# Eight layers on one core: the first feed-forward, recurrent and token-expansion stages rebuilt

## The diff under test

Feed-forward: the rows are transposed unnormalised, a product with the centring matrix takes the mean out of the weights, and the scale 1/deviation is applied when the result is added. The three bf16 parts of the bias rows are split as 128 x 9 columns by GpSimd during the attention before, and turned to rows by nine small products. Recurrent stage: ScalarE normalises the rows, GpSimd scales the patches, ScalarE's copy of the chosen matrix takes the context's scale, and measuring comes one step later. GpSimd's mask work moves from the recurrent stage to the routing stage, and one cast to ScalarE in the expansion. Expansion: all four tiles go through each step together, and spreading uses 32-row strips of a pair matrix. The context is loaded in 4 pieces instead of 8.

```diff
 def sum_products(pe, part):
     if part == 0:
...
+        pe.wait_ge(sem("biases_split"), 1)
+        for c in range(9):
+            nc.tensor.matmul(bias_spot(c), bias_parts[:, :, c], identb[:], start=True, stop=True)
 def ffn0_vector(dve):
-    def norm_b(b, k): ... norm(row32[:, k % 2, :], b)
     def add(b, k):
-        nc.vector.tensor_tensor(x_all[:, b, :], x_all[:, b, :], ps[:, 2 + k % 2, 0:128], ALU.add)
+        nc.vector.scalar_tensor_tensor(x_all[:, b, :], ps[:, 2 + k, 0:128], inv_all[:, b:b + 1],
+                                       x_all[:, b, :], ALU.mult, ALU.add)
-    steps(dve, B, [(0, norm_b), (3, add)])
+    steps(dve, B, [(3, add), (4, lambda b, k: measure(dve, after("added"), b))])
 def ffn0_scalar(act):
+    act.wait_ge(sem("wc_ready"), 1)
+    nc.scalar.activation(rowT2[:], ps[:, 5, 0:128], ACT.Copy)
+    for c, n in ((0, 4), (4, 4), (8, 1)):
+        nc.scalar.activation(bias_rows[:, 128 * c:128 * (c + n)], bias_spot(c, n), ACT.Copy)
+    act.wait_ge(sem("wc_centred"), 1)
+    nc.scalar.activation(wc[:], ps[:, 6, 0:128], ACT.Copy)
     steps(act, B, [(1, take_rows(act))])
 def ffn0_tensor(pe):
+    nc.tensor.matmul(ps[:, 6, 0:128], centre[:], rowT2[:], start=True, stop=True)
-    steps(pe, B, [(1, turn_rows(pe)), (2, multiply)])
+    steps(pe, B, [(1, turn_x(pe)), (2, multiply)])
 def depool_vector(dve):
-    def norm_b(b, k): ... norm(row32[:, k % 2, :], b)
-        nc.vector.scalar_tensor_tensor(patch[:, k % 2, :], ctx_all[:, b, 0:D], ctx_inv[:, bass.ts(b, 1)],
-                                       g_init[:], ALU.mult, ALU.mult)
 def depool_scalar(act):
-        nc.scalar.activation(spread[:, k % 2, :], ps[:, 6, 0:128], ACT.Copy)
+        nc.scalar.activation(spread[:, k % 2, :], ps[:, 6, 0:128], ACT.Copy, scale=ctx_inv[:, b:b + 1])
+    def norm_b(b, k):
+        nc.scalar.activation(row32[:, k % 2, :], x_all[:, b, :], ACT.Identity,
+                             bias=shift_all[:, b:b + 1], scale=inv_all[:, b:b + 1])
-    steps(act, B, [(0, spread_lens), (4, take_matrix), (4, take_rows(act))])
+    steps(act, B, [(0, spread_lens), (3, norm_b), (4, take_matrix), (4, take_rows(act))])
+def depool_gpsimd(pool):
+    def take_patch(b, k):
+        wait_reuse(pool, after("used"), b, 2)
+        nc.gpsimd.tensor_tensor(patch[:, k % 2, :], ctx_all[:, b, 0:D], g_init[:], ALU.mult)
+    steps(pool, B, [(3, take_patch)])
 def expand_tensor(pe):
-    for T in range(TILES): (transpose, 4 + 4 products, transpose of pick, then)
-        for half in range(2):
-            nc.tensor.matmul(ps[:, 4 + half, :], rowT2[:], probs[:, 1, 512 * half:512 * half + 512])
+    (8 transposes of pick_pair, 4 of the rows)
+    for c in range(4):
+        nc.tensor.matmul(ps[:, c, :], w1_l1[:, 128 * c:128 * c + 128], x1_rowsT (128 x 512))
+    for c in range(4):
+        pe.wait_ge(sem("ex_gelu"), c + 1)
+        for T in range(TILES):
+            nc.tensor.matmul(ps[:, 4 + T, 0:128], hidden[:, c, 128 * T:128 * T + 128], w2_l1[:, c, :])
+    for T in range(TILES):
+        for o in range(2):
+            for j in range(4):
+                strip = slice(32 * j, 32 * j + 32)
+                nc.tensor.matmul(ps[:, 4 * (T % 2) + j, 128 * o:128 * o + 128],
+                                 pairT[strip, o, 128 * T:128 * T + 128], x1_tiles[strip, T, :])
 def expand_vector(dve): (normalise, add and weigh all four tiles in one operation each; then)
+    for T in range(TILES):
+        V.tensor_tensor(part, part, ps[:, 4 * (T % 2):4 * (T % 2) + 4, 0:256], ALU.add)
+        if T: measure_tile(T - 1)
-X_PARTS, CTX_PARTS = 4, 8
+X_PARTS, CTX_PARTS = 4, 4
```

More of the change, by code:

```diff
@@ L398, in copy_rows @@
                     context_loaded(pool, b)
+                    if b == 28:
+                        split_biases(pool)
                 src = ctx_all[:, b, 0:D] if raw else qk_tiles[:, b, 128:256] if L == "L1" else kv_all[:, b, 0:D]
@@ L726, in build @@
         rw_row = sb("rw_row", [128, D])
-        pick_pair = kv_all[:, 16:20, :].rearrange("p a b -> p (a b)").rearrange("p (b n) -> p b n", b=B)
+        pick_pair = kv_all[:, 16:20, :].rearrange("p a b -> p (a b)").rearrange("p (o h n) -> p o h n", o=2, h=B // 2)
         qk_tiles = kv_all[:, 20:24, :]
@@ L769, in build @@
         scale2 = sb("scale2", [128, RING])
-        w_part = q_pad[:].rearrange("p k r -> p (k r)")[:, 0:1152]
         z_all = ctx_all[:, 16:32, :].rearrange("p a b -> p (a b)").rearrange("p (b d) -> p b d", b=B)
@@ L811, in take_rows, with bias_spot @@
             return stage
+        def bias_spot(c, n=1):
+            bank, at = ((0, 0), (0, 128), (0, 256), (0, 384), (4, 0), (4, 128), (4, 256), (4, 384), (5, 384))[c]
+            return ps[0:3, bank, at:at + 128 * n]
         def sum_products(pe, part):
@@ L825, in ffn0_vector @@
         def ffn0_vector(dve):
-            def norm_b(b, k):
-                wait_reuse(dve, after("turned"), b, 2)
-                norm(row32[:, k % 2, :], b).then_inc(sem("normed"), 1)
             def add(b, k):
                 dve.wait_ge(*after("used", b + 1))
[L832 to L836, removed]
-            steps(dve, B, [(0, norm_b), (3, add)])
+                nc.vector.scalar_tensor_tensor(x_all[:, b, :], ps[:, 2 + k, 0:128], inv_all[:, b:b + 1], x_all[:, b, :],
+                                               ALU.mult, ALU.add).then_inc(sem("added"), 1)
+            steps(dve, B, [(3, add), (4, lambda b, k: measure(dve, after("added"), b))])
             dve.wait_ge(sem("valid_counted"), 1)
-            nc.vector.tensor_scalar(k_scale[:, 1, :], ps[:, 4, 0:B], 0.5, 16 ** -0.5, ALU.is_gt, ALU.mult)
-            nc.vector.tensor_scalar(any_valid, ps[:, 4, 0:B], 0.5, None, ALU.is_gt)
+            nc.vector.tensor_scalar(k_scale[:, 1, :], ps[:, 7, 0:B], 0.5, 16 ** -0.5, ALU.is_gt, ALU.mult)
+            nc.vector.tensor_scalar(any_valid, ps[:, 7, 0:B], 0.5, None, ALU.is_gt)
         def ffn0_scalar(act):
+            act.wait_ge(sem("wc_ready"), 1)
+            nc.scalar.activation(rowT2[:], ps[:, 5, 0:128], ACT.Copy).then_inc(sem("wc_taken"), 1)
+            for c, n in ((0, 4), (4, 4), (8, 1)):
+                nc.scalar.activation(bias_rows[:, 128 * c:128 * (c + n)], bias_spot(c, n), ACT.Copy)
+            act.wait_ge(sem("wc_centred"), 1)
+            nc.scalar.activation(wc[:], ps[:, 6, 0:128], ACT.Copy).then_inc(sem("wc_taken"), 1)
             steps(act, B, [(1, take_rows(act))])
@@ L847, in multiply @@
                 pe.wait_ge(*after("rowT", b + 1))
-                wait_reuse(pe, after("added"), b, 2)
-                nc.tensor.matmul(ps[:, 2 + k % 2, 0:128], rowT[:, k % 2, :], wc[:], start=True,
+                wait_reuse(pe, after("added"), b, RING)
+                nc.tensor.matmul(ps[:, 2 + k, 0:128], rowT[:, k % 2, :], wc[:], start=True,
                                  stop=True).then_inc(sem("used"), 1)
+            pe.wait_ge(sem("wc_taken"), 1)
+            nc.tensor.matmul(ps[:, 6, 0:128], centre[:], rowT2[:], start=True, stop=True).then_inc(sem("wc_centred"), 1)
+            pe.wait_ge(sem("wc_taken"), 2)
             pe.wait_ge(sem("valid_ready"), 1)
-            nc.tensor.matmul(ps[:, 4, 0:B], ones[:], ik_f[:], start=True, stop=True).then_inc(sem("valid_counted"), 1)
-            pe.wait_ge(sem("wc_taken"), 1)
-            steps(pe, B, [(1, turn_rows(pe)), (2, multiply)])
+            nc.tensor.matmul(ps[:, 7, 0:B], ones[:], ik_f[:], start=True, stop=True).then_inc(sem("valid_counted"), 1)
+            steps(pe, B, [(1, turn_x(pe)), (2, multiply)])
         def depool_vector(dve):
[L862 to L866, removed]
-                nc.vector.scalar_tensor_tensor(patch[:, k % 2, :], ctx_all[:, b, 0:D], ctx_inv[:, bass.ts(b, 1)],
-                                               g_init[:], ALU.mult, ALU.mult).then_inc(sem("dp_patch"), 1)
+            nc.vector.scalar_tensor_tensor(shift_all[:], mean_all[:], -1.0, inv_all[:, 0:B], ALU.mult,
+                                           ALU.mult).then_inc(sem("dp_shift"), 1)
             def find(b, k):
@@ L896, in add @@
                                         ALU.add).then_inc(sem("added"), 1)
-                measure(dve, after("added"), b)
             def step(items):
                 in_turns(*([find(*items[1])] if 1 in items else []), *([choose(*items[3])] if 3 in items else []))
-                if 3 in items:
-                    norm_b(*items[3])
                 if 6 in items:
                     add(*items[6])
-            whole_steps(dve, B, 6, step)
+                if 7 in items:
+                    measure(dve, after("added"), items[7][0])
+            whole_steps(dve, B, 7, step)
         def depool_scalar(act):
@@ L915, in take_matrix @@
                 wait_reuse(act, after("used"), b, 2)
-                nc.scalar.activation(spread[:, k % 2, :], ps[:, 6, 0:128], ACT.Copy).then_inc(sem("dp_spread"), 1)
-            steps(act, B, [(0, spread_lens), (4, take_matrix), (4, take_rows(act))])
```

(136 more changed lines are left out.)

## The program it belongs to

```python
x = x + _L0_xattn_ref(ctx, _layernorm(x), b, seq_len)         # attention, 16 heads
# L0 feed-forward: eight linear experts without a function between, summed
mid = einsum('amh,ehn->aemn', _layernorm(x), w1); x = x + einsum('aemn,enh->amh', mid, w2)
# L1 recurrent part, on xn = _layernorm(x), context of 32 x 128 x 256
h = rmsnorm(xn, g_res) @ W_in.T + b_in
u = rmsnorm(ctx, g_init)[..., :128] * exp(-0.001)              # patches
s = scan(lambda l, r: (lA * rA, lU * rA + rU), (a, u))         # a = constant decay
x = x + h + s[clip(cumsum(boundary_mask) - 1, 0, plen - 1)]
# L1 feed-forward, on xn: 15 tokens of 128 are chosen in each batch row by a router
x1 = x_sel + attention(rmsnorm(x_sel, ln1))
x2 = x1 + gelu(rmsnorm(x1, ln2) @ w1) @ w2                     # 128 -> 512 -> 128
out = zeros.at[sel_idx].set(x2 * w_sel) ; x = x + out + xn * (1 - sel_mask)
```

## The kernel as it stood

| | |
|---|---|
| three runs, us | 1579.38, 1576.63, 1598.29 |
| profiled execution, us (span) | 1591.3 (1589.6) |
| granted TensorE clock, mean | 0.888 |
| busy share: TensorE, VectorE, ScalarE, GpSimd | 84%, 63%, 37%, 22% |
| normalisation L259 on VectorE, feed-forward stage | 32 x, mean 845 ns |
| normalisation L259 on VectorE, recurrent stage | 32 x, mean 341 ns |
| wait of L930's products for VectorE's L889, recurrent stage | 8.7 us in all |

### Its profile

One profiled execution on the slowest core, in us unless ns is written; L12 is line 12 of the kernel. 1 busy time (PEld: TensorE's weight loads), 2 busy tenths in 40 slices (PEclk: granted clock), 3 DMA queues, 4 the chain that ended last, 5 costly groups with the idle time before them and its releaser, 6 DMA issues. The chain is left out here.

```text
span 1589.6 us, 37183 instructions
## 1 busy us (share of the span) xinstructions
PE 1338.4 (84%) x13668; PEld 880.5 (55%) x13668; DVE 1005.3 (63%) x2955; ACT 593.8 (37%) x1306; POOL 346.0 (22%) x988
## 2 busy tenths in 40 slices
PE   3888866864955888799899888889999986999998
PEld 3777744643532677344465777533788863444443
DVE  5677658996443577599733688642677755555554
ACT  3666622333211566222234455654344440111111
POOL 1222253000030243000011332322455542000000
PEclk9999977886965699799899799965899996999999
DMA  9300000000000000000000000001000000000000
GB/s 278 94 2 3 3 1 1 1 1 1 1 1 0 2 3 3 1 1 1 1 1 1 2 3 2 2 0 39 17 3 3 3 2 1 7 7 13 7 7 13
DMA packets 25254, 21.13 MB, mean 13 GB/s; under 512 B 4783, under 2 KB 21499, under 8 KB 25086
## 3 DMA queue, kind: packets, MB, share of 16 engines
q1 hardware_dynamic: 24078, 18.68, 4.1%
q10 hardware_dynamic: 1008, 0.16, 0.1%
HBM read 16.75 MB, written 2.10 MB: 12 GB/s over the span
## 5 line engine op out<-in xcount | busy, mean ns | idle before, releaser
L311 DVE TENSOR_REDUCE neg_max<-ps 128x8 f32<-128x1024 f32 (+1 forms) x264 | 253.9, 962 | 172.5 <-PE ps L568 168.8
L557 PE MATMUL ps<-qTm,kT 32*128 32x512 f32 (+1 forms) x1056 | 250.6, 549 | 27.2 <-DVE neg_max L311 15.0
L568 PE MATMUL ps<-kT,qTm 32*128 32x128 f32 x3200 | 245.6, 290 | 0.9 <-issue 0.7
L568 PEld LDWEIGHTS ps<-kT,qTm 32*128 32x128 f32 x3200 | 221.5, 201 | 7.2 <-issue 4.6
L474 ACT ACTIVATE probs<-ps,bias_col 128x512 f32<-128x512 f32 (+1 forms) x192 | 159.3, 830 | 125.3 <-PE ps L576 125.3
L672 PE MATMUL ps<-probs,v_wide 128*32 128x128 f32 x3200 | 117.1, 279 | 32.5 <-DVE o_sb L350 27.8
L1704 PE MATMUL ps<-kv_all,ctx_all 128*128 128x512 f32 x256 | 134.1, 605 | 5.2 <-DVE kv_all L1618 5.2
L557 PEld LDWEIGHTS ps<-qTm,kT 32*128 32x128 f32 x1056 | 85.0, 189 | 88.1 <-issue 44.9
L1682 PE MATMUL ps<-q_all,ctx_all 128*128 128x512 f32 x256 | 132.3, 600 | 0.0
L1642 ACT ACTIVATE kv_all<-ps,b_col 128x512 f32<-128x512 f32 x64 | 44.0, 687 | 218.7 <-PE ps L1682 218.7
L1618 DVE TENSOR_SCALAR kv_all<-ps,b_col 128x512 f32<-128x512 f32 x64 | 48.0, 750 | 116.4 <-PE ps L1682 116.4
(11 more groups left out here) (367 smaller groups left out, 2663.3 us busy)
## 6 DMA issues: line engine op xcount, KB each, us to landing
ctx_all<-in_ctx SPq DMA_DIRECT2D x8, 512.0 KB, 8.3
x_all<-in_x SPq DMA_DIRECT2D x4, 512.0 KB, 7.1
out<-x_all SPq DMA_DIRECT2D x8, 256.0 KB, 2.3
ctx_all<-in_W1T SPq DMA_DIRECT2D x1, 1024.0 KB, 5.3
tap_w<-in_conv_wT SPq DMA_DIRECT2D x1, 768.0 KB
w_l<-in_w SPq DMA_DIRECT2D x2, 256.0 KB
rope<-in_c_rope SPq DMA_DIRECT2D x1, 256.0 KB
cls_mask<-in_amask SPq DMA_DIRECT2D x1, 256.0 KB
```

The costliest lines, as they stand in the source:

```text
L311: nc.vector.tensor_reduce(neg_max[:, k, H2 * u:H2 * u + H2].rearrange("p (a h) -> p a h", a=2), ps[:, 4 * u:4 * u + 2, 0:N].rearrange("p a ...
L557: nc.tensor.matmul(score_bank(g), kT[rows_of(g), k, :], qTm[rows_of(g), k, 0:N], start=not masked_scores, stop=False, skip_group_check=True)
L568: last = nc.tensor.matmul(pair_of(u, g)[:, 128 * i:128 * i + 128], qTm[rows_of(g), k, 128 * i:128 * i + 128], kT[rows_of(g), k, :], start= ...
```

## Expected

The prediction took three changed stages to run between full engine drains, so each saving reaches the end undiminished: 18 + 2 + 6 + 29 - 2 = 53 us, giving 1526 us, range 1508 to 1545.

## On the chip

New time over old: 0.9565, so faster.

The changed kernel took 1514.88 us (median of four runs, 1511.47 to 1517.63) against 1579.83 us before (1576.63 to 1598.29): a ratio of 0.9565 with a 95% interval of 0.9488 to 0.9641. The profiled execution took 1511.5 us, with a span of 1509.8 us and a mean granted clock of 0.916. That is 80 us under the profiled execution of before, more than the 65 us between the medians. Some 72 us of it lie in the changed stages; 8 us lie in the stages behind the expansion, whose code is the same (1075.3 against 1067.2 us, at a run's mean clock of 0.888 against 0.916) and belong to the one execution that was profiled.

The account below looks back on a forecast made before the run.

Parts of the forecast that it names:

- three terms: Forecast savings by stage: expansion 29 us, feed-forward 18 us, recurrent 2 us at its start plus 6 us in its steps.
- Expansion, 29 us forecast: Expansion stage, 65.8 us before: fewer spreading products, and hidden and output products run once for four tiles, save some 29 us.
- The terms named, 16, 4 and 12 us: Expansion time left: about 16 us products at the low clock, 4 us VectorE work between, 12 us adding and measuring.
- shrink to a few: Expansion stage: the spreading products, 15.1 us before, were claimed to shrink to a few.
- Feed-forward, 18 us forecast: Feed-forward stage: dropping VectorE's normalisation and moving GpSimd's bias split out saves 18 us, with about 1 us more set-up.
- 2 us ahead of its steps and 6 us in them forecast: Recurrent stage: 2 us from GpSimd work leaving its start; 6 us from steps shedding two VectorE operations of about 0.35 us.
- The deduction made for GpSimd holding VectorE up in each step: Recurrent steps: GpSimd, now scaling patches, may hold VectorE up; allowed for in the 6 us counted, without its own size.
- Against it, 2 us forecast: Added costs: about 1 us for GpSimd's mask work moved to routing and 1 us for bias products.
- The feared path: GpSimd's patches hold three VectorE operations a step by 0.45 us each, masks hold routing 8 us: about 1583 us; slower: 0.02.

## Review

### Why the prediction was right in its direction and too small in its sum

The main cause of the measured 65 us is the token-expansion stage: running its chain of dependent steps once for all four token tiles. With the expansion of before put back alone the kernel took 1552.8 us instead of 1514.9, 37.9 us more; with only the spreading of before put back, and the tiles still together, it took 1517.7 us and the stage 33.2 instead of 28.4 us. So of the 37.3 us that the stage lost, 32.5 are the merging and 4.8 the 32-row strips of the new spreading. The time lay within the forecast range, but the forecast sum was 53 us where the medians are 65 us apart and the ratio gives 69 us; three terms were sized too low (29, 18 and 8 us, where the stages lost 37.3, 22.7 and 12.2).

- **Expansion, 29 us forecast, 37.3 measured.** The step that failed is the assumption that all remaining products run at the low clock, 16 us of them. From the transposes to the last output product the trace shows 11.2 us. In the hidden products a pass first starts every 0.85 us and from about 423.6 us on every 0.43 us: the granted clock was 0.50 (the lower level, 1.2 GHz) from 418.0 to 423.6 us and 0.96 (nearly all at the upper, 2.4 GHz) from there to 430.0. TensorE had worked since 418.13 us with one wait of 0.78 us; before, waits of 2.3 to 3.7 us stood ahead of each tile's spreading and of 3.2 us ahead of each next tile's transposition. That the missing waits brought the higher clock fits all the runs, but was not tried apart from the merging.

  VectorE's work between the products took 2.3 us instead of 4, with the first spreading in it, and adding and measuring 10.8 instead of 12. The terms named, 16, 4 and 12 us, leave 33.8 of the 65.8 us as gain and not 29; the sum fits only with some 5 us more for the stage's start, where 3.9 us stand in the trace (414.20 to 418.13).

  The argument that the spreading products "shrink to a few" held, 15.1 us of them down to 2.6, but it carried little: 4.8 us. Part of the merging's 32.5 us is the clock: nearly the same products, with the old spreading both times, kept TensorE busy for 34.3 us one tile at a time and for 19.1 us together, at mean clocks of 0.55 and 0.81. How much of that reached the end was not separated from the waits.
- **Feed-forward, 18 us forecast, 22.7 measured.** The reading that GpSimd's work on the bias rows held up VectorE's normalisations was right. With the normalisation put back and GpSimd's work kept out, it took 332 ns instead of a mean of 845, and the stage 25.1 us; with GpSimd's work put back and no normalisation, the stage took 25.7 us and ended with GpSimd's last operation. Either removal alone gives nearly the whole gain, since the delay needs both: of 22.7 us, removing both saves 3.5 to 4.1 us more than removing one (measuring came one step later in all of these). The term was mis-sized because the forecast allowed TensorE up to 0.75 us an item; items took 0.66 us at the low clock and 0.48 us at the high one, where all but the first few ran (granted clock 1.00 from 226.3 to 238 us). It also left out what measuring one step later saves: with the normalisation back, the time from the add to the next operation was 0.20 us, against 0.31 before.
- **Recurrent stage, 2 us ahead of its steps and 6 us in them forecast, 12.2 measured.** The loop from VectorE's search to TensorE's next product was forecast at about 2 us, and the step came out at 1.99 us. That the loop sets it is shown by the patch put back on VectorE: it changed the stretch by 0.2 us (70.95 against 70.78). The deduction made for GpSimd holding VectorE up in each step failed: the patch is released by the last product of a step and starts once the end of VectorE's search, the step's last operation on SBUF alone ahead of the add, is under way; that operation took 279 to 285 ns in all 32 steps, and the add behind it, which takes its product from PSUM, 279 to 289 ns. With the normalisation on ScalarE, moving the patch to GpSimd thus cost nothing and gained nothing.

  With normalisation and patch both put back on VectorE the stretch took 74.5 us, so the two are only 3.8 us of the gain. Most of the rest is 0.18 us a step, from 2.29 before to 2.11 with both back on VectorE: measuring one step later (0.11 us, as above) and the plainer patch operation (0.27 to 0.20 us to the next start), 5.8 us over 32 steps. This is read from the spacing of the operations; neither was tried alone. About 1.3 us of the steps' saving remain, with a mean clock of 0.90 against 0.83, not isolated.

  The constants ahead of the steps lost 1.3 us instead of 2. What had held VectorE there was not the work on the bias rows, as the forecast had it, but GpSimd's cast of `sel`: beside its 1.89 us one VectorE operation took 1.90 us, and 0.17 us after the change. GpSimd's first patches now lie beside the first two operations there, which took 0.52 and 0.48 us instead of 0.22 and 0.21.
- **Against it, 2 us forecast.** The attention before grew by 1.1 us, which the bias products and the context's load in 4 pieces share in an unknown way, and routing, with the mask work in it, by 0.3 us.
- **The feared path** to 1583 us, GpSimd holding three VectorE operations in each step and the moved masks routing by 8 us, did not arise: no operation of the step was held, as given above, and routing grew by 0.3 us.

What stays open: the stages up to the expansion's end lost 71 us together in the two profiled executions, and the medians differ by 65. The runs of before spread over 22 us, so the difference can't be put down to a stage.

### What to carry to other kernels

Price a chain of small dependent steps by how often it is run, not by the busy time inside it: four tiles in series cost 65.7 us with TensorE busy for half of it, and the same chain run once cost 33.2 us even with the old spreading in it. Busy time read at the low clock is not fixed either: nearly the same products were 34.3 us in series and 19.1 us together. Where one engine's work slows another's, look for which one of the pair is enough to remove, and don't add both gains. Before moving work off an engine, look for a loop that sets the step: the patch moved to GpSimd changed the stretch by 0.2 us. And try putting a dependent operation of the same engine one pipeline step later: in the feed-forward stage it cut the time from the add to the next operation from 0.31 to 0.20 us.

### What the runs showed of the hardware that was not expected

GpSimd held up some VectorE operations and not others. A normalisation from SBUF to SBUF beside a 2.35 us GpSimd operation took 2.16 us; an add with one operand from PSUM and measuring from SBUF, beside the same kind of GpSimd operation, took 0.33 and 0.28 us as they do alone. The Trainium skill, page "SBUF — State Buffer", section "Who interferes with whom", says that a VectorE instruction with at most one SBUF input, outside the modes that use two ports, does not contend with GpSimd, and counts `tensor_scalar` among the operations that can. The trace agrees on all three operations.

More TensorE work in a stage did not mean a higher granted clock here: the expansion of before held 34 us of products in 65.8 us at a mean clock of 0.55, the merged one 15 us in 28.3 us at 0.74, and with the old spreading in it 19 us in 33.2 us at 0.81.

Measuring on VectorE, when it waits for the add just before it on the same engine, started 0.31 us after that add's start (128 x 128 elements each); measuring another row, with nothing to wait for, it started after 0.20 us.
